# Newton inverse norms on VectorE and a new TensorE order in a fused norm, attention and projection kernel

## What was changed

The square root leaves ScalarE, with the semaphores to and from it. VectorE makes the inverse root from a bit pattern and three Newton steps, eleven small instructions with a drain ahead of each. In its order the scaling of q and k comes before the pooling of tile 4, and the copy of v after that scaling. On TensorE the projection of a tile is split into a q, k part and a v part; scores 3 stand between the group means and the group variances of the second chunk, and the v part of tile 7 stands behind the transposes of the output.

```diff
+RSQRT_GUESS, NEWTON_STEPS = 0x5F3759DF, 3
...
+        newton = sb("newton", [P, LC, 2 * HEADS])
+        norm2_bits, rnorm_bits, newton_bits = (v[:, :, :].bitcast(I32) for v in (norm2, rnorm, newton))
...
-        qk_done, qkv_done = sem("qk_done"), sem("qkv_done")
+        qk_done, qkv_done, v_copied = sem("qk_done"), sem("qkv_done"), sem("v_copied")
...
                     act.wait_ge(qk_done, a * LC + lc + 1)
                     act.activation(qk_sq[:, lc, :], bank(lc), ACT.Square).then_inc(qk_squared, 1)
 
-            def root_norms(a):
-                act.wait_ge(norm_ready, a + 1)
-                act.activation(rnorm[:, :, :], norm2[:, :, :], ACT.Sqrt).then_inc(norm_root, 1)
-
             def copy_qk(a):
                 act.wait_ge(qk_turned, a + 1)
                 q, k = (q_last, k_last) if a == B - 1 else (q_t, k_t)
...
                 square(b, 3)
                 if a >= 0:
                     square_qk(a)
-                if a < B - 2:
-                    square(b, 4)
-                if a >= 0:
-                    root_norms(a)
-                if a == B - 2:
-                    square(b, 4)
+                square(b, 4)
                 if c >= 0:
                     copy_gram(c)
                     copy_attention(c)
...
             exps(c, 1)
             exps(c, 2)
             square_qk(a)
-            root_norms(a)
-
-            act.activation(table_load[:, :], ones[:, 0:1], ACT.Exp)
             copy_qk(a)
             exps(c, 3)
             exps(a, 0)
...
 
             def copy_v(a):
                 dve.wait_ge(qkv_done, (a + 1) * TILES)
-                dve.tensor_copy(v_sb, bank(2).rearrange("p (l n) -> p l n", l=LC))
+                dve.tensor_copy(v_sb, bank(2).rearrange("p (l n) -> p l n", l=LC)).then_inc(v_copied, 1)
 
             def norms_qk(a):
 
...
                     dve.tensor_reduce(norm2[:, lc, :], qk_sq[:, lc, :].rearrange("p (g d) -> p g d", d=DH),
                                       AX.X, ALU.add)
                 dve.drain()
-                dve.tensor_scalar(norm2[:, :, :], norm2[:, :, :], EPS_NORM ** 2, None, ALU.max)\
-                    .then_inc(norm_ready, 1)
+                dve.tensor_scalar(norm2[:, :, :], norm2[:, :, :], EPS_NORM ** 2, None, ALU.max)
+
+            def invert_norms():
+
+                dve.drain()
+                dve.tensor_scalar(newton_bits, norm2_bits, 1, None, ALU.logical_shift_right)
+                dve.drain()
+                dve.tensor_scalar(rnorm_bits, newton_bits, -1.0, float(RSQRT_GUESS), ALU.mult, ALU.add)
+                for _ in range(NEWTON_STEPS):
+                    dve.drain()
+                    dve.tensor_tensor(newton[:, :, :], rnorm[:, :, :], rnorm[:, :, :], ALU.mult)
+                    dve.drain()
+                    dve.scalar_tensor_tensor(newton[:, :, :], newton[:, :, :], -0.5, norm2[:, :, :],
+                                             ALU.mult, ALU.mult)
+                    dve.drain()
+                    dve.scalar_tensor_tensor(rnorm[:, :, :], newton[:, :, :], 1.5, rnorm[:, :, :],
+                                             ALU.add, ALU.mult)
+                dve.drain()
 
             def scale_qk(a):
 
-                dve.wait_ge(norm_root, a + 1)
-                dve.reciprocal(rnorm[:, :, :], rnorm[:, :, :])
-                dve.drain()
+                invert_norms()
                 dve.tensor_tensor(rnorm[:, :, HEADS:], rnorm[:, :, HEADS:],
                                   temp.unsqueeze(1).to_broadcast([P, LC, HEADS]), ALU.mult)
                 dve.drain()
...
                     chunk_dev(b, 0)
                     if a >= 0:
                         norms_qk(a)
-                        copy_v(a)
                     if c >= 0:
                         centre(c)
                     chunk_var(b, 0)
-                    pool_tile(b, 4)
                     if a >= 0:
                         scale_qk(a)
+                        copy_v(a)
+                    pool_tile(b, 4)
                     if c >= 0:
                         add_cov(c)
                     pool_tile(b, 5)
...
 
                 pe.wait_ge(var_ready, chunk_no(b, i) + 1)
 
-            def qkv(b, t):
+            def project_qk(b, t):
                 pe.wait_ge(xn_ready, b * TILES + t + 1)
                 if t == 0:
                     if b == 0:
...
                                      skip_group_check=True)
                     if t == TILES - 1:
                         last.then_inc(qk_done, 1)
+
+            def project_v(b, t):
+                if t == 0:
+                    wait(pe, v_copied, b)
                 for lc in range(LC):
 
                     last = pe.matmul(bank(2)[:, lc * TD:(lc + 1) * TD],
...
                                      rhs=w_t[:, t, 2 * TD:3 * TD], start=(t == 0 and lc == 0),
                                      stop=(t == TILES - 1), skip_group_check=True)
                 last.then_inc(qkv_done, 1)
+
+            def qkv(b, t):
+                project_qk(b, t)
+                project_v(b, t)
 
             def turn_qk(a):
 
...
                     mix(c, 0)
                 if a >= 0:
                     group_means(a, 1)
+                if c >= 0:
+                    scores(c, 3)
+                if a >= 0:
                     group_vars(a, 1)
                 if c >= 0:
-                    scores(c, 3)
                     turn_e(c, 2)
                     group_sums_read(a, 1)
                     mix(c, 1)
...
                 if c >= 0:
                     mix(c, 3)
                 if a >= 0:
-                    qkv(a, 7)
+                    project_qk(a, 7)
                 if c >= 0:
                     turn_output(c)
+                if a >= 0:
+                    project_v(a, 7)
                 group_means(b, 0)
                 if c >= 0:
                     position_mean(c)
```

More of the change, by code:

```diff
@@ L20 @@
 U8 = mybir.dt.uint8
+I32 = mybir.dt.int32
 ALU = mybir.AluOpType
@@ L175, in program @@
         mu_mean = sb("mu_mean", [P, CC])
-        table_load = sb("table_load", [P, 1])
         bn = sb("bn", [P, 6, TILES])
@@ L200, in program @@
         var_ready, xn_ready = sem("var_ready"), sem("xn_ready")
-        qk_done, qkv_done = sem("qk_done"), sem("qkv_done")
+        qk_done, qkv_done, v_copied = sem("qk_done"), sem("qkv_done"), sem("v_copied")
         qk_squared, qk_scaled, qk_turned = sem("qk_squared"), sem("qk_scaled"), sem("qk_turned")
-        norm_ready, norm_root, qk_copied = sem("norm_ready"), sem("norm_root"), sem("qk_copied")
+        qk_copied = sem("qk_copied")
         scored, max_ready, exp_done = sem("scored"), sem("max_ready"), sem("exp_done")
```

## The program it belongs to

```python
v = group_norm(x, 32 groups)                          # x: (16, 1024, 64, 64) f32
xr = v.reshape(b, c, 16, 4, 16, 4).mean(axis=(3, 5))  # 256 positions
q, k, v = split(einsum('bchw,oc->bohw', xr, w_qkv))   # 256 channels each, 8 heads of 32
q = q / max(sqrt(sum(q * q, -1)), 1e-12)              # the same for k
attn = softmax(einsum('bhld,bhmd->bhlm', q, k) * temperature)
out = einsum('bhlm,bhmd->bhld', attn, v)
out = bilinear(out, 64 x 64);  out = einsum('bchw,oc->bohw', out, w_proj)
out = (out - mean) * rsqrt(var + 1e-5) * gamma + beta # batch norm over all 16 items
return x + out
```

## Baseline

| | us |
|---|---|
| median of 3 runs | 1055.61 (1052.35 to 1068.74) |
| span of the profiled execution, slowest core | 1082.5 |
| spans of the eight cores | 1059.9 to 1082.5 |
| PE busy | 917.4 (85%) |
| DVE busy | 759.1 (70%) |
| ACT busy | 791.9 (73%) |
| POOL busy | 648.0 (60%) |
| q1 DMA | 91.2% of 16 engines' span |

### Profiler output for the unedited kernel

The page is one execution under the profiler, slowest core; times in us unless marked ns, Lnnn a source line. Parts: engine busy times, 40 slices in busy tenths (PEclk is TensorE's granted clock), DMA queues, the critical chain, the costliest instruction groups (busy, mean ns, idle before and its releaser), DMA issues.

```text
span 1082.5 us, 11801 instructions; the slowest of 8 cores (1059.9 to 1082.5 us)
## 1 busy us (share of the span) xinstructions
PE 917.4 (85%) x3922; PEld 554.3 (51%) x3922; DVE 759.1 (70%) x825; ACT 791.9 (73%) x1062; POOL 648.0 (60%) x647
## 2 busy tenths in 40 slices
PE   0055799999999999999999999999999999999950
PEld 0033456565555555555555555555555656655520
DVE  2154778687878777777878787877787765577750
ACT  0666779797979797979797979796978653478850
POOL 4377766667677767677767676776676610343300
PEclk9996688788888878778888787978887899999985
DMA  9999999999989999999999999999998335499998
GB/s 274 338 345 344 341 341 336 296 328 323 327 289 332 340 336 309 326 303 327 323 339 303 332 293 316 310 345 323 309 337 289 141 131 180 156 291 324 334 360 322
DMA packets 25468, 330.48 MB, mean 305 GB/s; under 512 B 2624, under 2 KB 3648, under 8 KB 5824
## 3 DMA queue, kind: packets, MB, share of 16 engines
q1 hardware_dynamic: 25408, 329.73, 91.2%
HBM read 296.17 MB, written 33.55 MB: 305 GB/s over the span
## 4 chain that ended last, share of the span: by engine, by line
PE 47%; POOL 13%; issue 13%; DVE 9%; DMA 7%; POOLq 3%; SPq 2%; ACT 1%; DVEq 0%; ACTq 0%
PE ps L855 13%; POOL slots L355 11%; DMA slots<-item 7%; PE ps L1135 7%; PE ps L862 6%; PE ps L923 5%; DVE slots L580 5%; PE ps L911 4%; PE ps L896 3%; PE ps L949 3%; PE ps L1097 2%; SPq L276 2%; PE ps L940 2%; PE ps L875 1%; POOL slots L391 1%
## 5 line engine op out<-in xcount | busy, mean ns | idle before, releaser
L442 ACT ACTIVATE slots<-slots 128x4096 uint8<-128x4096 f32 x128 | 475.0, 3715 | 26.1 <-DMA slots<-item 26.1
L355 POOL TENSOR_TENSOR slots<-slots 128x2048 f32<-128x2048 f32 x95 | 428.4, 4530 | 40.8 <-DMA slots<-item 37.7
L580 DVE TENSOR_REDUCE slots<-slots 128x256 f32<-128x2048 f32 (+1 forms) x128 | 361.2, 2827 | 32.1 <-POOL slots L355 32.1
L855 PE MATMUL ps<-slots 128*128 128x512 f32 x512 | 294.2, 704 | 5.5 <-POOL slots L391 5.5
L855 PEld LDWEIGHTS ps<-slots 128*128 128x128 f32 x512 | 104.4, 220 | 107.8 <-issue 91.4
L862 PEld LDWEIGHTS ps<-slots 128*128 128x128 f32 x512 | 112.3, 219 | 86.1 <-issue 76.4
L862 PE MATMUL ps<-slots 128*128 128x256 f32 x512 | 153.5, 429 | 0.0
L467 ACT ACTIVATE slots<-ps,neg_max 128x256 f32<-128x256 f32 x256 | 118.0, 476 | 47.1 <-DVE neg_max L634 33.0
L642 DVE COPY slots<-ps 128x1024 f32<-128x1024 f32 x64 | 78.2, 1222 | 47.9 <-PE ps L923 27.6
L634 DVE TENSOR_REDUCE neg_max<-ps 128x4 f32<-128x1024 f32 x64 | 78.3, 1223 | 46.3 <-PE ps L896 46.1
L816 DVE TENSOR_TENSOR slots<-slots,ps 128x1024 f32<-128x1024 f32 x64 | 77.3, 1219 | 21.9 <-ACT ps L559 19.5
(11 more groups left out here) (100 smaller groups left out, 973.3 us busy)
## 6 DMA issues: line engine op xcount, KB each, us to landing
slots<-item SPq DMA_DIRECT2D x139, 2048.0 KB, 15.4
out<-slots SPq DMA_DIRECT2D x14, 2048.0 KB, 27.7
out<-slots SPq DMA_DIRECT2D x8, 512.0 KB, 19.1
slots<-w_qkv_t SPq DMA_DIRECT2D x1, 3072.0 KB, 26.3
wp_n<-w_proj SPq DMA_DIRECT2D x1, 1024.0 KB, 22.9
con<-tables SPq DMA_DIRECT2D x1, 460.0 KB, 5.8
```

Source lines behind the costliest of these rows:

```text
L355: pool.tensor_tensor(paired_rows[m % 2].rearrange("p (a r w) -> p a r w", r=2, w=W), rows[:, :, 0:2, :], rows[:, :, 2:4, :], ALU.add)\
L442: act.activation(junk[:, n % 2, :], slots[:, s, :], ACT.Square, bias=slots[:, s, 0:1], scale=-1.0, accum_out=sumsq[:, b % 2, t:t + 1]).the ...
L580: dve.tensor_reduce(dst, src, AX.XY, ALU.add).then_inc(pooled_done, 1)
L855: last = pe.matmul(bank(lc), lhsT=pooled[:, t, lc * P:(lc + 1) * P], rhs=w_t[:, t, 0:2 * TD], start=(t == 0), stop=(t == TILES - 1), skip_ ...
```

## Timing with the edit

The kernel now needs 5.1% more time.

The changed kernel takes 1112.65 us (1105.87 to 1116.30, 4 runs) against 1062.17 us of the kernel before in the same set (1052.35 to 1104.68): a ratio of 1.051, 95% interval 1.039 to 1.064. It is slower by 5%. Some executions of either kernel run longer at a lower granted clock; the ratio leaves them out, and the profiled one of before is among them (1082.5 us against timed runs from 1052, with a granted clock of 0.83 in its stream against 0.88 in that of the changed kernel). So differences between the two traces are smaller than those between the times. TensorE's waits in the trace of before may also be too short: of the changed kernel's cores, the four with a clock of 0.82 to 0.84 waited 55 us in the stream on the mean, the four with 0.91 to 0.92 waited 91 us.

The account below looks back on a forecast made before the run. TensorE was taken to set the pace at 53.9 us an item, DMA a close second. 1055.6 - 19 (TensorE's order) + 10 (VectorE's change) = 1047, with 1 us more gained from the freer ScalarE: 1046 us, range 1032 to 1062.

Parts of the forecast that it names:

- the cost of VectorE's change: Between group variance and scaling of q and k: 0.1 to 1.4 us more an item, about 10 us of TensorE's path.
- TensorE's order removes the wait for the group variance and that for the normalised output: In TensorE's stream: 9.0 us of position-mean wait and most of 19.6 us at the group variance go; 19 us removed.
- only half of one wait coming back: At scores 3 on TensorE: about half the 19.6 us group-variance wait returns, as its exponentials end at 612.7 against 612.1.
- Eleven small instructions: On VectorE before the scaling: 0.18 to 0.3 us each plus 0.08 us a drain, 2.9 to 4.2 us against 2.8.
- in exchange for the pooling: Between variance and scaling: Newton instructions replace a pooling of 2.28 us, its 0.15 us copy and a 0.34 us reciprocal.
- VectorE's idle time of 11 us an item: In the stream of fifteen items: VectorE has about 11 us of slack an item, so TensorE sets the pace.
- The strongest way to the other side: Pooling of tile 4 ends some 6 us later, TensorE waits 2 us more an item for normalised tiles: 1074 us.
- the DMA share of the stream: In the stream of items: DMA share 0.97 at 321 GB/s, a close second limit leaving 1.6 to 3.2 us an item.

## Looking back

### Why the prediction was wrong

The forecast was 1046 us, range 1032 to 1062, with 10% for slower by over 2%. Measured were 1112.65 us, 5% slower. The main cause is the inverse norms by Newton steps on VectorE: with both new orders kept and only the square root put back on ScalarE the kernel took 1059.9 us (ratio 1.011 against 1.051), and with one Newton step in place of three 1068.2 us (1.019). The step of the forecast that failed is the cost of VectorE's change, Newton steps and new order together: it was put at 10 us and measured 57 us (1110.2 us with TensorE's order left as it was, against 1053.0 before).

- *TensorE's order removes the wait for the group variance and that for the normalised output, about 19 us.* Right for the waits it named: 19.6 and 9.0 us became 5.8 and 1.6. But the 19 us had only half of one wait coming back, so this term was far too large as well. With TensorE's order alone the kernel gained 0.4% (1049.5 against 1053.0 us), since 16 us of waits for exponentials, 10 for a copied product and 9 for the copy of transposed exponentials took their place. With Newton in, that order was worth nothing: the kernel took 1110.2 us without it and 1112.7 with it.
- *Eleven small instructions take 2.9 to 4.2 us against 2.8 us of what stood there, and TensorE waits about 10 us more for the scaled q and k.* Right in both, taken as the difference to the kernel before: they ran from 595.50 to 598.49, 3.0 us with 0.27 us from start to start, and TensorE's wait rose from 19.0 to 29.6 us. The Trainium skill, page VectorE: DVE Perf Modes, section Rules for kernel authors, advises to minimise the number of chained VectorE instructions rather than their semaphores. The trace agrees: some 0.07 us of each 0.27 was no work of the instruction, and six instructions fewer brought the scaling 1.7 us forward.
- *The sum took the eleven instructions in exchange for the pooling that had stood there, and so charged them 0.1 to 1.4 us an item.* This is the step that failed: 57 us in place of 10. The pooling did not go away, it moved behind the chain and the scaling. It ended 7.7 us after the variance in place of 2.4, and the maximum of the first of four rounds of scores, behind it in VectorE's fixed order, began 12.6 us after it in place of 9.8. In the stream (119 to 820 us of the profiled executions, mean of eight cores) TensorE's wait for exponentials rose from 2.6 to 32.3 us and GpSimd's for poolings from 4.0 to 37.7. The first comes with VectorE's new order: with the square root and TensorE's new order it was 14.3 us, and 39.0 us once VectorE's was added, at a cost in time of 1.5%. What Newton adds to the new order shows at the place that the forecast had named. There the order by itself took TensorE's wait for the scaled q and k to nothing, and one Newton step left it at 2.0 us; three steps made it 23.7. TensorE has 2.9 us of other work between the variance and the transposes of q and k; a scaling that starts 1.85 us after the variance is in time, one that starts 3.57 us after it is 1.5 us late in each item. These 21.7 us are nearly all of the 22.5 us by which the stream of the mean core is longer with three steps than with one. VectorE's idle time of 11 us an item does not help, as in the changed kernel it lies elsewhere in its order: on the slowest core 68 us of the stream ahead of the group sums and 30 us ahead of the copies of transposed exponentials.
- *The strongest way to the other side: a pooling of tile 4 some 6 us later, 2 us more in each item, 1074 us.* The shift was right (5.3 us), GpSimd's pairing did wait for it, and the chance of 10% for slower by over 2% was far too low for a chain seen to push it. The waits that TensorE shows are others, though: its wait for normalised tiles was 4.3 us in the stream against the 28 us of that account, and the DMA share of the stream was 0.95 to 0.98 by core, where it had been 0.96 to 0.97.
- *VectorE's order came into the sum only as a cost.* It costs 1.5% with the square root (ratios 1.011 against 0.996 without it), but it saves 9% with Newton: with Newton steps and both old orders the kernel took 1220.5 us, with VectorE's new order 1110.2. In the old place, behind the pooling, the small instructions met GpSimd's pairing of rows and two in each item lasted 4.4 us in place of 0.19; VectorE's busy time rose by 124 us for the same instructions. The prediction's 0.18 to 0.3 us an instruction held only because the order had moved them out of GpSimd's way, which it did not see.

So the 5% are, by ratios of runs and added in this sequence, about -0.4% for TensorE's order, +1.5% for VectorE's, and +4% for Newton in place of the root, of which two of three steps carry 3.2%. In another sequence the shares differ: Newton with both old orders cost 16%. What stays open is the remaining 0.8% between one step (1.019) and the square root (1.011): with one step the scaling even starts sooner after the variance, 1.85 us against 2.27 us, and TensorE's waits in the stream are shorter (54.8 us against 68.3), but at a lower granted clock in the profiled executions (0.87 against 0.90). The unequal loss of the cores stays open as well: in one execution of the changed kernel four cores with a mean granted clock of 0.82 to 0.84 took 1103 to 1114 us and four at 0.91 to 0.92 took 1071 to 1085. In an execution with TensorE's old order no core fell below 0.87 and the slowest still took 1104 us, so the low clock is not the main cause.

### What to carry to other kernels

An engine at 70% with a fixed order may have no slack at a given place. Ask what stands behind the added instructions and who waits for it, and measure the shift at each product that another engine needs, here the scaled q and k and the maximum. Work that is moved behind an addition is not saved by it. Compare the start of such a product with the moment at which its reader is free: here 1.7 us more in front of the scaling went from fully hidden to a wait in every item. Moving 0.23 us and two table loads off ScalarE was paid for with 3.0 us in a dependent row on VectorE. Before small two-input instructions are put on VectorE, look at what GpSimd does at that moment.

### What the hardware showed that was not expected

With Newton steps behind the pooling, VectorE instructions over 128x32 f32 with two inputs in SBUF, 0.19 us when alone, lasted 4.38 and 4.40 us beside GpSimd's additions of some 4.5 us, and each ended when the addition did. Beside GpSimd's scalings of 0.56 us they lasted 0.46 us, and an operation with one int32 input of the same size lasted 0.42 us in place of 0.18. The poolings, a reduction with one input of 2048 elements, took 2.28 us beside the same additions, as everywhere. The Trainium skill, page SBUF — State Buffer, section Who interferes with whom, states that VectorE and GpSimd share one pair of SBUF ports under an exclusive lock, that a VectorE instruction with two SBUF inputs contends for it with a GpSimd instruction that reads SBUF, and that a tensor_reduce on trn2 never does. The traces agree in both halves.
